# Turning the parts of the row maxima on VectorE in 32x32 blocks, with the maxima 23 instead of 27 units ahead

**Profiler page.** The page is one execution under the profiler, slowest core; times in us unless marked ns, Lnnn a source line. Parts: engine busy times, 40 slices in busy tenths (PEclk is TensorE's granted clock), DMA queues, the critical chain, the costliest instruction groups (busy, mean ns, idle before and its releaser), DMA issues. The chain is left out here.

```text
span 628.6 us, 11216 instructions
## 1 busy us (share of the span) xinstructions
PE 527.1 (84%) x2875; PEld 298.5 (47%) x2876; DVE 389.8 (62%) x1239; ACT 311.3 (50%) x641; POOL 288.4 (46%) x385
## 2 busy tenths in 40 slices
PE   2656969998898797979989898989989998999990
PEld 1222223333343242422423564568878887888650
DVE  2446877768669875797655247245555555555486
ACT  1311746675565563645576130146766777667200
POOL 4615350162612644204161067616666666666462
PEclk8768998999999997998999999989999999999996
DMA  9797593039800498101002995935544555444592
GB/s 216 167 195 152 133 119 36 28 113 141 91 2 28 111 224 131 55 2 62 28 29 78 439 379 178 302 106 150 154 154 146 153 156 154 150 154 132 210 413 92
DMA packets 59511, 90.55 MB, mean 144 GB/s; under 512 B 7479, under 2 KB 50263, under 8 KB 58967
## 3 DMA queue, kind: packets, MB, share of 16 engines
q1 hardware_dynamic: 49494, 66.69, 43.7%
q0 software_dynamic: 7680, 21.37, 9.8%
q10 hardware_dynamic: 2304, 2.10, 1.0%
HBM read 55.56 MB, written 34.28 MB: 143 GB/s over the span
## 5 line engine op out<-in xcount | busy, mean ns | idle before, releaser
L1253 DVE TENSOR_REDUCE mx<-m_bank 128x1 f32<-128x512 f32 x256 | 167.4, 684 | 72.7 <-PE m_bank L678 70.9
L864 ACT ACTIVATE weights<-s_bank 128x512 f32<-128x512 f32 x256 | 141.9, 604 | 103.4 <-PE s_bank L666 102.8
L678 PE MATMUL m_bank<-weights 96*128 96x512 bf16 x256 | 100.9, 402 | 16.8 <-DMA weights<-parts 9.9
L1072 POOL DMA_INDIRECT choice_rows<-late,dest_k x96 | 94.1, 981 | 35.3 <-POOL dest_k L1064 24.6
L666 PE MATMUL s_bank<-weights 99*128 99x512 bf16 x256 | 98.9, 394 | 9.7 <-DMA weights<-mrow 8.6
L784 PE MATMUL m_bank<-late,early 128*128 128x128 f32 x768 | 103.0, 278 | 0.0
L784 PEld LDWEIGHTS m_bank<-late,early 128*128 128x128 f32 x768 | 94.8, 194 | 0.3 <-ACT early L895 0.2
L1033 POOL DMA_INDIRECT slot_rows<-xrow,slot_i x64 | 62.4, 975 | 51.2 <-DVEq L1241 31.6
L692 PE MATMUL o_bank<-weights 128*32 128x512 f32 x512 | 72.5, 640 | 0.0
L1370 DVE TENSOR_TENSOR late<-m_bank,late 128x128 f32<-128x128 f32 x96 | 28.0, 292 | 57.5 <-ACT late L906 57.5
L666 PEld LDWEIGHTS s_bank<-weights 99*128 99x128 bf16 x256 | 25.4, 100 | 72.3 <-ACT weights L864 30.9
(11 more groups left out here) (159 smaller groups left out, 767.8 us busy)
## 6 DMA issues: line engine op xcount, KB each, us to landing
late<-slot_rows SPq DMA_DIRECT2D x96, 134.0 KB, 2.1
weights<-in_wall SPq DMA_DIRECT2D x4, 3072.0 KB, 21.4
weights<-parts SPq DMA_DIRECT2D x36, 256.0 KB, 10.8
weights<-choice_rows SPq DMA_DIRECT2D x16, 512.0 KB, 10.2
parts<-early SPq DMA_DIRECT2D x16, 384.0 KB, 2.9
slot_rows<-zeros SPq DMA_DIRECT2D x33, 134.0 KB, 3.3
weights<-parts SPq DMA_DIRECT2D x24, 128.0 KB, 4.6
early<-in_ctxT SPq DMA_DIRECT2D x4, 512.0 KB, 5.6
```

The lines of the kernel that those rows point to most:

```text
L678: pe.matmul(m_bank[n % M_BANKS][:, :], qs[b % 2][0:SHIFT_ROW, h, t * P:(t + 1) * P], ks[b % 2][0:SHIFT_ROW, h, :], start=True, stop=True). ...
L864: act.activation(expo[s % P_RING], s_bank[s % S_BANKS][:, :], ACT.Exp, scale=SCALE).then_inc(exp_done, 1)
L1072: pool.indirect_dma_start(choice_rows, bass.IndirectOffsetOnAxis(ap=dest_k[r][:, 0:1], axis=0), yo[:, r, :], None).then_inc(z_out[r], 16)
L1253: dve.tensor_reduce(mx[:, g % 2, t * GH + j:t * GH + j + 1], m_bank[n % M_BANKS][:, :], AX.X, ALU.max, negate=True).then_inc(m_done, 1)
```

**Old kernel.**

| what | value |
|---|---|
| median of 3 launches | 628.46 us (624.8 to 630.4) |
| profiled execution, its own time | 630.41 us |
| profiled execution, span of the core | 628.6 us |
| mean granted TensorE clock | 0.947 |
| DVE busy from 200 to 240 us / from 120 to 160 us | 31.20 / 28.77 of 40 us |
| PE busy from 200 to 240 us / from 120 to 160 us | 35.73 / 37.16 of 40 us |
| ACT busy from 200 to 240 us / from 120 to 160 us | 23.43 / 23.60 of 40 us |
| operand blocks `weights<-parts`, 36 DMAs of 256 KB | land 10.8 us after issue (median) |
| row loads `late<-slot_rows`, 96 DMAs of 134 KB | land 2.1 us after issue (median) |

**Reference program.**

```python
def attention(k, q, v, ...):                    # k = v = ctx, q = layernorm(x); 4 batches of 512 rows, D = 256
    kp = k @ Wk.T + bk
    qp = q @ Wq.T + bq
    kh = kp.reshape(B, T_v, H, hd).transpose(0, 2, 1, 3)      # 16 heads of 16
    qh = qp.reshape(B, T_q, H, hd).transpose(0, 2, 1, 3)
    att = softmax(einsum('bhqd,bhkd->bhqk', qh, kh) * scale, axis=-1)
    y = einsum('bhqk,bhkd->bhqd', att, v_heads)
    return y @ Wc.T + bc
x = x + attention(ctx, layernorm(x), ctx, ...)
x = x + moe(layernorm(x))    # router, top 4 of 32 experts, gated hidden of 128, plus a shared expert of 512
```

**Change tried.** The four TensorE transposes of `MR`, their PSUM bank and VectorE's copy out of it (`mrow`) go. VectorE instead writes the parts into a tile whose inner size is padded to 32, and one `transpose` turns every 32x32 block. After that the 128 rows of a tile lie in four blocks (`QUARTERS`) of partitions, so four DMAs instead of one put a group's rows into `qs`, in pieces of 32 bf16. `AHEAD` goes from 27 to 23, and the slots of batch 1's stages move with it.

```diff
-AHEAD = 27
+AHEAD = 23
@@ stage_plan
-    for u, stage in ((-27, ("NT", 1, 0)), (-25, ("NT", 1, 1)), (-22, ("K", 1, 0)), (-17, ("K", 1, 1)),
-                     (-12, ("Q", 1, 0)), (-4, ("Q", 1, 1))):
+    for u, stage in ((-23, ("NT", 1, 0)), (-21, ("NT", 1, 1)), (-18, ("K", 1, 0)), (-14, ("K", 1, 1)),
+                     (-10, ("Q", 1, 0)), (-4, ("Q", 1, 1))):
...
-        put(UNITS * g - 7, "MR", g)
...
+ROW_SLOT = {UNITS * g - AHEAD + UNITS + 2: g for g in range(GROUPS)}
+QUARTERS = P // 32
...
-        msplit = sb("msplit", [P, QT, 3, GH], BF16)
-        mrow = sb("mrow", [3 * GH, T], BF16)
+        msplit = sb("msplit", [P, QT, 32], BF16)
+        msparts = [msplit[:, :, s * GH:(s + 1) * GH] for s in range(3)]
+        mturn = sb("mturn", [P, QT, 32], BF16)
@@ sync: shift_rows(g)
-                sp.wait_ge(misc_free, through("MR", g))
-                sp.dma_start(qs[b % 2][SHIFT_ROW:ROWS, gg * GH:(gg + 1) * GH, :], mrow[:, :]).then_inc(shift[g % 2], 16)
+                sp.wait_ge(msp, g + 1)
+                rows = qs[b % 2][SHIFT_ROW:ROWS, gg * GH:(gg + 1) * GH, :]\
+                    .rearrange("s j (t k q) -> s j t k q", t=QT, k=QUARTERS)
+                for k in range(QUARTERS):
+                    sp.dma_start(rows[:, :, :, k, :], mturn[32 * k:32 * k + 3 * GH, :, :]).then_inc(shift[g % 2], 16)
...
-                    if name == "MR":
-                        shift_rows(*arg)
+                if s in ROW_SLOT:
+                    shift_rows(ROW_SLOT[s])
@@ tensor
-                elif name == "MR":
-                    pe.wait_ge(msp, arg[0] + 1)
-                    pe.wait_ge(idents, 2)
-                    for t in range(QT):
-                        mm = pe.transpose(miscb[0:3 * GH, t * P:(t + 1) * P],
-                                          msplit[:, t, :, :].rearrange("p s j -> p (s j)"), identb[:, :])
...
-                        pe.wait_ge(shift[g % 2], 16 * (g // 2 + 1))
+                        pe.wait_ge(shift[g % 2], 16 * QUARTERS * (g // 2 + 1))
@@ vector
+            link(dve.memset(msplit[:, :, :], 0.0))
...
-                        dve.wait_ge(misc_full, through("MR", g - 1))
                         dve.wait_ge(msp, g)
-                    link(dve.tensor_copy(msplit[:, :, 0, :], m))
+                    link(dve.tensor_copy(msparts[0], m))
...
-                    dve.tensor_tensor(msplit[:, :, 2, :], r, msplit[:, :, 1, :], ALU.subtract).then_inc(msp, 1)
+                    link(dve.tensor_tensor(msparts[2], r, msparts[1], ALU.subtract))
+                    if g:
+                        dve.wait_ge(shift[(g - 1) % 2], 16 * QUARTERS * ((g - 1) // 2 + 1))
+                    dve.transpose(mturn[:, :, :], msplit[:, :, :]).then_inc(msp, 1)
...
-                if name == "MR":
-                    g, = arg
-                    dve.wait_ge(misc_full, through(name, *arg))
-                    if g:
-                        dve.wait_ge(shift[(g - 1) % 2], 16 * ((g - 1) // 2 + 1))
-                    dve.tensor_copy(mrow[:, :], miscb[0:3 * GH, 0:T]).then_inc(misc_free, 1)
```

More of the change, by code:

```diff
@@ L312, in build @@
         misc = ps("misc", [P, T])
-        miscb = misc[:, :].bitcast(BF16)
         ld_x = [sem(f"ld_x{b}") for b in range(B)]
@@ L714, in beside @@
                     pe.wait_ge(tile_rdy, 1)
+                    pe.wait_ge(idents, 2)
                     n = slice(0, SLOT_TILES)
@@ L1107, in split_maxima @@
                     if g:
-                        dve.wait_ge(misc_full, through("MR", g - 1))
                         dve.wait_ge(msp, g)
-                    link(dve.tensor_copy(msplit[:, :, 0, :], m))
+                    link(dve.tensor_copy(msparts[0], m))
                 elif step == 1:
-                    link(dve.tensor_tensor(r, m, msplit[:, :, 0, :], ALU.subtract))
+                    link(dve.tensor_tensor(r, m, msparts[0], ALU.subtract))
                 elif step == 2:
-                    link(dve.tensor_copy(msplit[:, :, 1, :], r))
+                    link(dve.tensor_copy(msparts[1], r))
                 else:
-                    dve.tensor_tensor(msplit[:, :, 2, :], r, msplit[:, :, 1, :], ALU.subtract).then_inc(msp, 1)
+                    link(dve.tensor_tensor(msparts[2], r, msparts[1], ALU.subtract))
+                    if g:
+                        dve.wait_ge(shift[(g - 1) % 2], 16 * QUARTERS * ((g - 1) // 2 + 1))
+                    dve.transpose(mturn[:, :, :], msplit[:, :, :]).then_inc(msp, 1)
             def norm_scaling(which, b):
@@ L1146, in stage @@
             def stage(name, *arg):
-                if name == "MR":
-                    g, = arg
-                    dve.wait_ge(misc_full, through(name, *arg))
-                    if g:
-                        dve.wait_ge(shift[(g - 1) % 2], 16 * ((g - 1) // 2 + 1))
-                    dve.tensor_copy(mrow[:, :], miscb[0:3 * GH, 0:T]).then_inc(misc_free, 1)
-                elif name == "YT":
+                if name == "YT":
                     g, = arg
@@ L1243, in _ @@
             for s in slots():
-                for st in STAGES_AT.get(s - 1, ()):
-                    if st[0] == "MR":
-                        stage(*st)
                 n = s + AHEAD
@@ L1259, in _ @@
                 for st in STAGES_AT.get(s - 1, ()):
-                    if st[0] != "MR":
-                        stage(*st)
+                    stage(*st)
                     if st[0] in ("K", "Q") and st[1] == 0:
```

**Outcome.** The edit cost 5.5% of the run time.

The changed kernel takes 663.32 us (median of 4 launches, 657.31 to 668.34) against 626.63 us of the kernel before in the same comparison (4 launches): a ratio of 1.055, 95% interval 1.044 to 1.065, so about 36 us slower. One of its four launches (668.34 us) ran in a slower state of the chip: the ratio leaves it out, and the median of the other three is 662.01 us. Here are the page's parts 1 and 2 of the kernel after.

The account below looks back on a forecast made before the run. No engine was taken as full: PE's in-order waits stretch slots to 1.08 us against 0.68 us of VectorE. Gross 16 + 7 + 3 = 26 us, counted as 15, less 8 added, nets 7: about 621 us, between 608 and 635.

Parts of the forecast that it names:

- 15 us gained: Attention on PE: gross 26 us from removed transposes, fewer waits for parts and an earlier start, of which 15 us were counted.
- Added: about 8 us: PE's waits for a group's rows: four DMA issues and a shorter lead, mostly just in time, cost together about 8 us.
- A shorter lead relaxes the operands' waits by 7 us: Batch operands needed 4 slots, 4.3 us, later: this takes most of 9.9 us of waits for parts, about 7 us gained.
- The start gains 3 us: Between the first maxima matmul at 37.3 and first column matmul at 64.4 us: up to 4 slots go, taken as 3 us.
- Removing the TensorE transposes: MR transposes on PE: their waits of 12.4 and 3.4 us go, about 16 us of the gross gain.
- halved the gain: Half the stalls only idled PE while VectorE and ScalarE emptied three banks each, so 26 us gross counts as 15.
- The strongest rival in the prediction: 64-byte-piece DMAs land behind 256 KB blocks, stopping PE 24 to 32 us over 16 groups: about 640 us; slower chance 0.20.

**Why the prediction was wrong.**

It forecast 621 us (608 to 635) from 15 us gained and 8 us lost; measured are 663.3 against 626.6 us. **The main cause: the constant that fell from 27 to 23 makes each group's maxima ready four slots later and also sets the place of their DMAs in SyncE's program order, now behind a store that waits for GpSimd, and the matmuls that need them then wait 48.3 us in all instead of 8.6 us.** With 27 put back, which also sends the rows four slots sooner, and the block transpose kept, the kernel took 632.4 us: 31 of the 36 us are the constant's.

- **"Added: about 8 us" of row waits is the step that failed: it measured 48.3 - 8.6 = 39.7 us.** The prediction counted four issues and a landing of some 5 us against 4.3 to 5.4 us of slots, and allowed about 0.5 us of wait in many groups. In a group with nothing else ahead of its rows the way took 4.2 us in six of seven cases, less than it said, but the lead was only 2.6 to 3.2 us: it had taken 4 to 5 slots at the mean of 1.08 us. So these seven groups waited 9.7 us, 1.4 us each. (Its own terms, 0.5 us in up to 16 groups and 2 us more in three, could come to 14 us, not 8.) The larger error is that it took the data as the only thing that a DMA waits for. It did not read what stands ahead of the rows in SyncE's queue. In their new slot, 16g-5 instead of 16g-7, they follow a store that waits for GpSimd's split: two groups waited 10.0 us for that. And in three groups the rows queue behind a burst of eight 256 KB blocks, 20.0 us against 8.6 before, where the prediction allowed 2 us more each. The other three groups waited 8.6 us.
- **The two halves, measured apart.** With the data early (27) and the DMAs left in their late place (slot 16g-5) the kernel took 653.3 us; with the data late (23) and the DMAs in their early place (16g-9), 651.4 us; with both early, 632.4. So each half costs about 20 us and they overlap. Moving the rows ahead of that one store in the same slot gave back about 7 us; the two kernels' intervals overlap, but the waits for rows fell by 7.9 us.
- **"A shorter lead relaxes the operands' waits by 7 us" was misread.** Of the 9.9 us for parts, one wait was 7.9 us long, and it is that of the first matmul at 37.3 us, for batch 0's operands, which no lead can move. In the changed kernel it is still there (8.3 us). Only 2 us were to be had.
- **"The start gains 3 us" fell too.** The first column matmul starts at 67.2 instead of 64.4 us. Its rows were ready sooner, at 56.3 instead of 59.4 us, but in both kernels SyncE sends them only behind a store of parts, at 62.9 and 61.9 us, and four issues end at 65.9 where one ended at 62.6.
- **Removing the TensorE transposes took away their 15.8 us of waits, as forecast, but brought no time.** With the lead kept at 27 the kernel is still 5 us slower than before. Its row waits are 13.3 us longer (21.9 against 8.6), and PE waits 7.3 us longer for maxima (13.9 against 6.6): together 20.6 us against the 15.8 removed. As far as these waits show, the stalls were covering VectorE, which takes 0.68 us for each maximum; the prediction had halved the gain for that, and none was left. With one DMA in place of four, the lead at 27 and, for it, 14.4 us more of transposes on VectorE, the row waits fell to 2.4 us but the waits for maxima rose to 27.3, and the time stayed at 632.8 us.
- **The clock was left out.** Behind the longest waits for rows the matmuls took 0.61 instead of 0.38 us; the mean granted clock from 60 to 340 us fell from 0.95 to 0.89. On the Trainium skill's page "TensorE: Matmul & The Clock Gate", section "What's actually happening", activity releases the throttle and idling brings it back; this trace agrees. Matmuls at the lower level cost about 19 us of the attention instead of about 10, an estimate from PE's timelines.
- **The strongest rival in the prediction had the right side**: small DMAs behind 256 KB blocks, 640 us. But it blamed the form of the DMAs. With TensorE's transposes and their one DMA kept, the lead cut to 23, batch 1's stages moved as in the change and `MR` moved from slot 16g-7 to 16g-4, the kernel took 655.0 us. The form does lengthen the waits: with one DMA of 1 KB rows in place of the four and the lead at 23 the row waits were 26.1 instead of 48.3 us, but that kernel has more transposes on VectorE, its waits for maxima were 23.3 instead of 11.3 us, and it still took 652.8 us.

What stays open: the block transpose's own 5 us at 27 units ahead (0.3 to 1.0% of the time), and with it the price of the four DMAs alone. Its row waits, with the blocks held behind the rows (slot 16g-9 instead of 16g-7), and the waits for VectorE both show, but no run parted them: the one DMA that removes the first makes VectorE busier.

**What to carry to other kernels.**

A queue of DMA issues is an in-order engine: when a constant moves an issue, list what stands ahead of it and what each of those waits for, before counting slots. If a constant sets both when data are ready and where their transfer is issued, time the two apart. And a wait on PE that goes away is worth only as much as the next engine has left: look at what VectorE does during the stall before counting it as gain.

**What the runs showed of the hardware.**

- A DMA costs SyncE's queue 0.71 us here for 12 partitions of 4 pieces of 64 bytes and 0.72 us for 12 partitions of 1 KB, while a store of 384 KB takes 0.36 to 0.51 us: the issue does not grow with the bytes.
- VectorE's block transpose takes 311 ns for 128 partitions and 299 ns for 32, both with 128 bf16 columns: four small ones cost 1.2 us, nearly four times one large one. The Trainium skill's page "VectorE: DVE Perf Modes", section "The three transpose paths", gives 311 ns for 128x128 bf16 in blocks of 32x32; the trace agrees.
- Rows sent behind eight operand blocks of 256 KB reach PE over 20 us after the first block is issued: 20.5 us in the kernel before (73.7 to 94.25), 22.2 with the block transpose and one DMA and 24.3 with four, both 27 ahead. From the issue of the rows themselves these are 7.1, 8.7 and 14.1 us, against 4.2 us for four DMAs in a quiet group (77.20 to 81.39 in the changed kernel).
